# A macaron block: the two halves of the attention denominators are exchanged by a VectorE shuffle instead of a TensorE product, and the two V products of a head group are issued together into two banks by turns

**Profiler page.** How to read it: one execution, slowest core, us unless ns; L and a number is a source line. 1 busy time by engine, 2 the same in 40 slices (tenths; PEclk the granted TensorE clock), 3 DMA queues, 4 the chain that set the end, 5 groups by cost and what they waited for, 6 DMA issues and landing times.

```text
span 638.1 us, 7615 instructions
## 1 busy us (share of the span) xinstructions
PE 569.5 (89%) x2968; PEld 410.1 (64%) x2968; DVE 326.5 (51%) x647; ACT 159.7 (25%) x286; POOL 88.5 (14%) x113
## 2 busy tenths in 40 slices
PE   1499999999999999599697979797999999999996
PEld 1288777788887676266353434334688887888884
DVE  5798999862412444756357667655311154211112
ACT  1342323211111111234234423444111112111110
POOL 5677000000500000111112211321000000000000
PEclk9999999999999999689699978898999999999999
DMA  7489210295175552017740000000590000100001
GB/s 212 148 255 307 72 48 31 71 337 250 32 140 125 72 61 36 2 41 126 119 83 1 5 0 1 6 0 1 149 338 24 0 1 1 66 2 0 1 0 67
DMA packets 40268, 51.54 MB, mean 81 GB/s; under 512 B 10700, under 2 KB 28214, under 8 KB 39832
## 3 DMA queue, kind: packets, MB, share of 16 engines
q1 hardware_dynamic: 35392, 40.13, 25.0%
q0 software_dynamic: 2656, 10.57, 5.1%
q10 hardware_dynamic: 2184, 0.35, 0.4%
HBM read 35.82 MB, written 15.02 MB: 80 GB/s over the span
## 4 chain that ended last, share of the span: by engine, by line
PE 56%; DVE 10%; ACT 2%; issue 1%; DMA 1%; ACTq 1%; DVEq 0%
PE bank L1339 25%; PE bank L1357 11%; DVE nm L1102 4%; PE bank L1422 3%; PE bank L1389 3%; PE bank L1496 3%; PE bank L1414 3%; PE bank L1468 2%; PE bank L1454 1%; PE bank L1489 1%; DVE den L1159 1%; DMA qp_b<-two 1%; PE bank L1370 1%; PE bank L1309 1%; DVE x L941 1%
## 5 line engine op out<-in xcount | busy, mean ns | idle before, releaser
L1357 PE MATMUL bank<-w_d,hs 128*128 128x512 f32 (+1 forms) x528 | 129.3, 394 | 2.6 <-DVE hs L932 1.3
L1357 PEld LDWEIGHTS bank<-w_d,hs 128*128 128x128 f32 (+1 forms) x528 | 97.9, 188 | 26.5 <-issue 4.0
L926 DVE TENSOR_TENSOR hf<-sil,bank 128x512 f32<-128x512 f32 (+1 forms) x44 | 30.1, 684 | 162.5 <-PE bank L1339 162.3
L1339 PE MATMUL bank<-xt,w_far 128*128 128x512 f32 (+1 forms) x384 | 92.5, 395 | 0.0
L1102 DVE TENSOR_REDUCE nm<-bank 128x2 f32<-128x512 f32 (+1 forms) x96 | 61.7, 684 | 56.1 <-PE bank L1422 55.6
L1339 PE MATMUL bank<-xt,w_mid 128*128 128x512 f32 x384 | 90.1, 390 | 0.0
L1339 PEld LDWEIGHTS bank<-xt,w_mid 128*128 128x128 f32 x384 | 72.0, 188 | 14.9
L1339 PEld LDWEIGHTS bank<-xt,w_far 128*128 128x128 f32 (+1 forms) x384 | 69.3, 181 | 18.2
L1339 PE MATMUL bank<-xt,w_near 128*128 128x512 f32 x288 | 72.2, 407 | 9.4 <-DVE w_near L895 9.4
L1339 PEld LDWEIGHTS bank<-xt,w_near 128*128 128x128 f32 x288 | 55.6, 196 | 23.1 <-issue 10.7
L644 ACT ACTIVATE sil<-bank 128x512 f32<-128x512 f32 (+1 forms) x44 | 26.2, 597 | 140.0 <-PE bank L1339 140.0
(11 more groups left out here) (148 smaller groups left out, 586.3 us busy)
## 6 DMA issues: line engine op xcount, KB each, us to landing
gate_up_part<-w_mid SPq DMA_DIRECT2D x1, 4096.0 KB, 15.5
q_rows<-qst SPq DMA_DIRECT2D x16, 256.0 KB, 3.7
w_mid<-gate_up_part SPq DMA_DIRECT2D x4, 1024.0 KB, 9.5
gate_up_part<-w_far SPq DMA_DIRECT2D x1, 3840.0 KB, 24.1
qp_a<-q_rows SPq DMA_DIRECT2D x24, 128.0 KB, 4.6
w_far<-gate_up_part SPq DMA_DIRECT2D x3, 1024.0 KB, 8.9
raw_d<-in_L_ffn_qweight_down SPq DMA_DIRECT2D x10, 256.0 KB, 3.4
x<-in_L_attn_hidden_states SPq DMA_DIRECT2D x8, 256.0 KB, 4.9
```

Source lines behind the costliest of these rows:

```text
L926: nc.vector.tensor_tensor(hf[0:jw(jt(s, p)), n % 2, :], sil[0:jw(jt(s, p)), n % 2, :], up_ps[0:jw(jt(s, p)), :], ALU.mult).then_inc(h_ok, 1)
L1339: ins = nc.tensor.matmul(ps[0:jw(j), :], w_gu(a, k, gu, j), xt[:, b, k, :], start=(k == 0 and q == 0), stop=(k == KT - 1 and q == 2))
L1357: ins = nc.tensor.matmul(acc[t][:, :], hs[0:jw(j), n % 2, a, t * P:(t + 1) * P], w_d[0:jw(j), j, b, :], start=(p == 0 and q == 0), stop=(p ...
```

**Starting point.**

| | before |
|---|---|
| median of 3 runs | 635.55 us (634.16 to 638.57) |
| profiled execution, first to last instruction | 638.1 us |
| TensorE busy | 569.5 us (89% of the span) |
| VectorE busy | 326.5 us (51%) |
| ScalarE busy | 159.7 us (25%) |
| GpSimd busy | 88.5 us (14%) |
| mean granted TensorE clock | 0.967 of 2.4 GHz |

**Task.**

```
x = x + 0.5 * ffn(layernorm(x))
x = x + attn(layernorm(x))
x = x + 0.5 * ffn(layernorm(x))        # the same ffn weights
```

```
qkv    = h @ Wqkv                       # q: 32 heads of 16; k, v: one head of 16 each
scores = q . k / 4 + slope[head] * (pos_k - pos_q), causal
attn   = softmax(scores) @ v            # (B, S, 512)
return attn @ Wo
```

**Modification.** Three edits go together.

1. `swap_sums` and its semaphore are gone, and with it the matrix `swap`; the tile that holds the causal mask in float32 is now called `above`, and the two copies that built the permutation are gone. `normalise(g)` first exchanges the halves of 16 partitions in `den` in place, by `stream_shuffle` with the same permutation in every block of 32 partitions, waits for it, takes the reciprocal in place from `den`, waits, and multiplies. It waits for `odd_heads(g)`, which is on its own engine, in place of `swap_sums(g)`.
2. `near_values(g - 1)` moves from steps n = 0, 3, 6, 9 to n = 1, 4, 7, 10, right ahead of `far_values(g - 1)`.
3. The sums of group g go to bank 2 or bank 3 by turns (`sums_bank(g)`), so `near_values(g)` waits for `odd_heads(g - 2)`, no more for `odd_heads(g - 1)`.

```diff
+        def sums_bank(g):
+
+            return bank[2 + g % 2]
...
                 if g >= 1:
                     act.wait_ge(a_norm, g)
-                    act.wait_ge(a_sw, g)
                 for dst, m in ((num, 4), (den, 5)):
-                    nc.scalar.activation(dst[:, :], bank[2][:, 0:S], ACT.Copy, scale=pmask[:, m:m + 1])\
+                    nc.scalar.activation(dst[:, :], sums_bank(g)[:, 0:S], ACT.Copy, scale=pmask[:, m:m + 1])\
                         .then_inc(a_even, 1)
...
-                st.did(nc.vector.tensor_copy(ident_b[:, :], ident[:, :]))
-                st.did(nc.vector.tensor_copy(causal[:, :], swap[:, :]))
-                st.wait()
-                to, of = (t[:, :].rearrange("p (i u d) -> p i u d", u=2, d=HD) for t in (swap, ident))
-                for u in range(2):
-                    nc.vector.tensor_copy(to[:, :, u, :], of[:, :, 1 - u, :]).then_inc(tables_ok, 1)
+                nc.vector.tensor_copy(ident_b[:, :], ident[:, :]).then_inc(tables_ok, 1)
+                nc.vector.tensor_copy(causal[:, :], above[:, :]).then_inc(tables_ok, 1)
...
             def normalise(g):
 
                 b, o = divmod(g, NO)
-                dve.wait_ge(a_sw, g + 1)
+                dve.wait_ge(a_odd, 2 * g + 2)
+                st.did(nc.vector.stream_shuffle(den[:, :], den[:, :], [(r + HD) % (2 * HD) for r in range(2 * HD)]))
+                st.wait()
+                st.did(nc.vector.reciprocal(den[:, :], den[:, :]))
+                st.wait()
                 if b >= 2:
                     dve.wait_ge(a_y, 2 * (b - 1))
-                ps = bank[3][:, (g % 2) * S:(g % 2) * S + S]
-                st.did(nc.vector.reciprocal(den[:, :], ps))
-                st.wait()
                 nc.vector.tensor_tensor(normed(b)[:, o, :], num[:, :], den[:, :], ALU.mult).then_inc(a_norm, 1)
...
                 if g == 0:
                     pe.wait_ge(x_upd, 8)
-                else:
-                    pe.wait_ge(a_odd, 2 * g)
+                if g >= 2:
+                    pe.wait_ge(a_odd, 2 * g - 2)
...
-            def swap_sums(g):
-
-                pe.wait_ge(a_odd, 2 * g + 2)
-                if g >= 2:
-                    pe.wait_ge(a_norm, g - 1)
-                nc.tensor.matmul(bank[3][:, (g % 2) * S:(g % 2) * S + S], swap[:, :], den[:, :], start=True,
-                                 stop=True).then_inc(a_sw, 1)
...
                     g = NO * b + n // 3
-                    if n % 3 == 0:
-                        if g >= 2:
-                            swap_sums(g - 2)
-                        if g >= 1:
-                            near_values(g - 1)
                     if n % 3 == 1 and g >= 1:
+                        near_values(g - 1)
                         far_values(g - 1)
...
-            swap_sums(NO * B - 2)
             near_values(NO * B - 1)
             gate_up(2, 0, 0)
             far_values(NO * B - 1)
             gate_up(2, 0, 1)
             gate_up(2, 1, 0)
-            swap_sums(NO * B - 1)
             gate_up(2, 1, 1)
```

More of the change, by code:

```diff
@@ L98, in macaron_block @@
     ident = place("ident", [P, P], F32, 4)
-    swap = place("swap", [P, P], F32, 4)
+    above = place("above", [P, P], F32, 4)
     ident_b = place("ident_b", [P, P], BF16, 2)
@@ L232, in macaron_block @@
         masks_ok = sem("partition_masks_ready")
-        tables_ok = sem("mask_and_swap_ready")
+        tables_ok = sem("mask_tables_ready")
         causal_f = sem("causal_mask_made")
@@ L264, in macaron_block @@
         a_odd = sem("odd_heads_added")
-        a_sw = sem("sums_swapped")
         a_norm = sem("attn_normed")
@@ L476, in _ @@
             st.did(nc.gpsimd.memset(ident[:, :], 0.0))
-            st.did(nc.gpsimd.memset(swap[:, :], 0.0))
+            st.did(nc.gpsimd.memset(above[:, :], 0.0))
             st.did(nc.gpsimd.memset(slope_in[:, :], 0.0))
@@ L482, in _ @@
                                     base=0, pattern=[[-1, P]], channel_multiplier=1).then_inc(consts, 1)
-            nc.gpsimd.affine_select(out=swap[:, :], in_=swap[:, :], compare_op=ALU.is_ge, fill=-1e30,
+            nc.gpsimd.affine_select(out=above[:, :], in_=above[:, :], compare_op=ALU.is_ge, fill=-1e30,
                                     base=0, pattern=[[-1, P]], channel_multiplier=1).then_inc(causal_f, 1)
@@ L1147, in odd_heads @@
                 for dst, m in ((num, 5), (den, 4)):
-                    nc.vector.scalar_tensor_tensor(out=dst[:, :], in0=bank[2][:, S:2 * S],
+                    nc.vector.scalar_tensor_tensor(out=dst[:, :], in0=sums_bank(g)[:, S:2 * S],
                                                    scalar=pmask[:, m:m + 1], in1=dst[:, :],
@@ L1463, in near_values @@
                     pe.wait_ge(x_upd, 8)
-                else:
-                    pe.wait_ge(a_odd, 2 * g)
+                if g >= 2:
+                    pe.wait_ge(a_odd, 2 * g - 2)
                 for u in range(2):
                     for i in range(4):
-                        ins = nc.tensor.matmul(bank[2][32 * i:32 * i + 32, u * S:(u + 1) * S],
+                        ins = nc.tensor.matmul(sums_bank(g)[32 * i:32 * i + 32, u * S:(u + 1) * S],
                                                vp[:, b % 3, 0, u, :], pt[o % 2][:, i, u, :],
@@ L1478, in far_values @@
                     for i in range(4):
-                        ins = nc.tensor.matmul(bank[2][32 * i:32 * i + 32, u * S + P:(u + 1) * S],
+                        ins = nc.tensor.matmul(sums_bank(g)[32 * i:32 * i + 32, u * S + P:(u + 1) * S],
                                                vp[:, b % 3, 1, u, :], pt_far[:, i, u, :],
```

**Effect.** The kernel now needs 0.64% less time.

The changed kernel takes 632.09 us median (20 runs, 628.48 to 636.28), the kernel before 635.85 (20 runs). The ratio is 0.9936, 95% interval [0.9917, 0.9954]: 4.1 us faster (2.9 to 5.3), which is half of the 7.7 us that were forecast and within 1%.

The account below looks back on a forecast made before the run. TensorE was taken to bound most of the kernel, VectorE 10% of the chain. Batches 0 to 3 with the way out summed 0.4 + 0.4 - 1.5 - 7.0 = -7.7 us, 635.55 to 627.9 us; range 620.5 to 638.

Parts of the forecast that it names:

- The shuffle's price: In normalise on VectorE: 0.42 us plus 0.03 us for the dependent wait, 0.45 us per shuffle.
- The rival with 1.75 us: The shuffle costs what the reciprocal does, with nine on the path: +4.3 us, 639.9 us; chance 0.06.
- The shuffles on the path: VectorE's chain gets longer by nine shuffles: 1, 3, 4 and 1 in batches 0 to 3.
- Batch 3 and the way out, -7.0: From batch 3 to the output projection: exchanges and waits for den leave TensorE, and gate_up starts sooner; -7.0 us.
- 1.4 comes back: Batch 3's first two groups: of 3.15 us lost, 1.4 returns as exponential waits and half-clock V products; 1.7 left.
- nearly all comes back: Batch 3's next two groups: of 2.3 us, nearly all returns as transposes wait for VectorE's LayerNorm; 0.2 left.
- Batch 0, +0.4: Batch 0: moved V product uncovers LayerNorm wait, 0.6 us; one exchange gives back 0.63; one shuffle adds 0.45; sum +0.4.
- Batches 1 and 2, +0.4 and -1.5: Shuffles lengthen VectorE's chain in both, 1.35 and 1.8 us; exchange and idle time go; +0.4 and -1.5 us.
- both idle times go: Batch 2: VectorE's waits of 1.59 and 1.35 us behind normalise vanish as exchange and V product leave.
- the gain stays in the last wait: Batch 3: ScalarE's exponentials fill every gap but the last wait and its exchange; -4.4 us, 631.1 us; chance 0.17.
- rival that idle time costs clock: Batches 1 and 3: less TensorE work drops its clock to half; +10.3 us, 645.9 us; chance 0.10.
- The signs of being wrong: Shuffle over 0.8 us, mean granted clock under 0.955, or batch 3 shortened by less than 3 us.

Follow-up runs that it names:

- e6: The changed kernel with the shuffle exchange done three times in a row: 640.43 us, ratio 1.0049.
- e1: The kernel before with the VectorE shuffle alone, V products at their old steps and one bank: 636.35 us, ratio 1.0021.
- e2: The changed kernel with near_values back at steps 0, 3, 6, 9 (shuffle and two banks, V products apart): 627.67 us, ratio 0.9895.
- e11: The changed kernel with near_values back at steps 0, 3, 6, 9 in batch 3 alone: 627.92 us, ratio 0.9846.
- e9: The changed kernel with batch 3's constant-row DMAs held until batch 1's max rows have landed: 632.81 us, ratio 0.9944.
- e8: Shuffle and two banks, V products at their old steps, batch 3's constant-row DMAs held until batch 1's max rows landed: 622.97 us, ratio 0.9811.
- e4: The kernel before with batch 3's constant-row DMAs held until batch 1's max rows have landed: 630.32 us, ratio 0.9926.
- e7: The changed kernel with two bf16 filler products ahead of each unit of scores in batches 1 and 2: 629.26 us, ratio 0.9855.
- e5: The changed kernel with an exchange-sized product that waits for nothing new ahead of each V product: 640.8 us, ratio 1.0073.

**Why the prediction was right in sign and twice too large.**

- **The shuffle's price** held: 0.437 us and 0.03 to the reciprocal, for 0.45. The estimate of 0.53 from the Trainium skill's tier table (VectorE: DVE Perf Modes, The perf-mode tier table) was too high. The Trainium skill's formula for a float32 `tensor_tensor` (VectorE: DVE Perf Modes, The TRN2 errata), (256 + 151) / 0.96, gives an estimate of 424 ns, nearer to this case's trace. The rival with 1.75 us is out.
- **The shuffles on the path**, nine of them, held in number as far as e6 can tell (7.2 to 8.3 us for 9 x 0.95); their places are open.
- **Batch 3 and the way out, -7.0.** Measured -2.6 in batch 3 and -1.4 behind it. The wait for `den` went and the gain by the second bank is real (e1 to e2), but two steps of the sum failed. "1.4 comes back" of the 3.15 us of the first two groups: all of it came back (14.0 us to step 5 before and after). I counted the waits that go with the exchange and not that the V product leaves the place where it covers the wait for exponentials; with it there e11 takes 9.8. The next term, "nearly all comes back", held: 14.9 and 14.9. And at the end 2.5 us went where I had 4.0: the V product that left step 9 now runs behind its transposes (1.71 us, partly at half clock), and I had priced that at nothing. The wait of 3.06 there is no loss of its own; it is the old 0.83 with the exchange, its wait and the V product taken out from ahead of it.
- **Batch 0, +0.4.** Measured -3.0, and not for the reasons given. I priced the move ahead of the transposes of step 3 (1.1 us idle, measured 1.21; its cost of 0.6 was too low, as the first five steps took 0.9 us more in the change and 2.9 in e9) and not that at step 9, where 1.13 became 2.76. With the constant rows out of the way on both sides, the place of the V products moves batch 0 by 6.3 us in the executions of e8 and e9, and by 3.2 if the change's own 51.4 is taken. Against that stands a gain I did not look for, the collision that the later shifted scores avoid, 4.7 us by e4. I took the DMA's landing as given: the 5.5 us of waiting were in the waits, and what had delayed it was not asked.
- **Batches 1 and 2, +0.4 and -1.5.** Measured -0.9 and +1.6 in one execution, which tells little: together +0.7, and in e9, the same code there, -3.2. The step that failed is "both idle times go": V products at half clock stand ahead of a unit either way, now both at one place, and the wait of 1.35 us became 2.81.
- **The rival "the gain stays in the last wait"** (-4.4 us, 631.1) came nearer than the forecast (627.9): the first four exchanges of batch 3, gone, gave nothing there. But ScalarE's exponentials need not fill every gap: with the V products at their old steps, e2 and e11 get 2.9 and 4.2 us out of the first two groups.
- **The clock.** The mechanism of the rival that idle time costs clock may be there, at a smaller size: 0.968 to 0.954 as means of the runs. Most of the fall comes with the shuffle alone (e1, 0.957), none with the second bank (e2, 0.962). Filling the waits in batches 1 and 2 gives back 2.8 us (e7), far from the 18 us that the rival priced. The Trainium skill says (TensorE: Matmul & The Clock Gate, A second HAM failure mode) that small idle times between groups make the clock swing; e7 agrees (0.954 to 0.974), e5 doesn't (0.950 with more work on TensorE), and the sign was not decided by it.
- **The signs of being wrong.** Of the three that I named two came true: the mean of the runs' clock is 0.954, under 0.955 (that of the profile, 0.957, is not), and batch 3 shortened by 2.6 us, less than 3. The shuffle's price did not.

So the time lies within the range partly by luck: an unseen loss of 3 to 6 us in batch 0 was about paid by an unseen gain of some 5, and batch 3 with the way out gave little more than half of its term. The most likely outcome, a gain of over 1%, did not come.

**What to carry to other kernels.**

When an instruction is moved, ask of each place that it leaves what it covered there: a V product that waits for nothing is worth most just ahead of an instruction that does wait, and here its leaving such places cost 9.8 us once the collision was out of the way. A wait that grows is no proof of the place: the one at step 9 grew from 0.83 to 3.06 us, and most of batch 3's loss was at steps 1 and 4. When a step that releases a transfer moves by 2 us, look at which other transfers it now meets or misses; a wait for a DMA that lands in 6.7 us, where its like lands in 2.2, is a question and not a constant. And try the parts of a change apart: here one of three gained 8.7 us, one nothing, and one lost 4.4 (by medians).

**What the runs showed of the hardware.**

- Two DMAs of 256 KB on one queue, the first started 0.4 to 0.6 us ahead of a 16 KB DMA on another, tripled its time to landing (2.2 to 6.6, 6.7 and 6.8 us), in each of three kernels with this overlap. The small one landed 0.2 to 0.5 us after the second large one each time.
- A `stream_shuffle` of 128x256 float32 takes 433 to 446 ns in the change, and the loading of its mask, a separate instruction ahead of each, 6 to 17 ns.
- The granted clock fell and rose at different places in executions of the same code, which moved single batches by 3 us (batch 0: 13.7 us at half clock in the change, 23.9 in e7 and e11). Filling waits with bf16 products raised it (0.954 to 0.974); a float32 product with an identity matrix at other places did not (0.950).
